# Expert products in groups of 256 rows instead of 512, rows gathered into four buffers, two inner blocks to one bank

### What does this kernel compute?

```python
def _L1_ffn_ref(hidden_states, ln_gamma, ln_beta, router_w, w1, w2):
    x = _layernorm(hidden_states, ln_gamma, ln_beta)
    tokens = x.reshape(-1, D)
    probs = jax.nn.softmax(tokens @ router_w, axis=-1)
    topw, topi = jax.lax.top_k(probs, TOP_K)               # TOP_K = 2
    topw = topw / jnp.sum(topw, axis=-1, keepdims=True)
    gates = gates.at[jnp.arange(T)[:, None], topi].set(topw)
    h = jax.nn.silu(jnp.einsum('td,edf->etf', tokens, w1))  # 192 -> 768
    y = jnp.einsum('etf,efd->etd', h, w2)                   # 768 -> 192
    out = jnp.einsum('te,etd->td', gates, y)
    return residual + out.reshape(Bz, Sz, D)
```

### Which lines change?

A group is 256 rows (two tiles) instead of 512. There are 72 groups (16384/256 = 64 and eight more), so 18,432 slots instead of 20,480, and every group still loads both weight matrices. A product of `first` has 256 moving columns instead of 512, and two blocks of the inner 768 share one PSUM bank and one activation. The transposed rows have two PSUM buffers instead of one, and the gathered rows four buffers of two tiles instead of two of four. A bank of the output belongs to a group's parity. The TensorE loop body holds four groups instead of two; the order within it stays. The tables by which the router sorts are sized for the new groups.

```diff
-GROUP_ROWS = TT * P
+SK = 2
+GROUP_ROWS = SK * P
 SLOT_GROUPS = 2 * TOKENS // GROUP_ROWS + 8
 SLOTS = SLOT_GROUPS * GROUP_ROWS
...
     M = hidden // P
-    PAIRS = SLOT_GROUPS // 2
+    FOURS = SLOT_GROUPS // 4
+    HALVES = M // 2
...
-        index = pt.sb("index", [P, 2, TT], I32)
-        index_out = pt.sb("index_out", [P, 2, TT], I32)
-        x = pt.sb("x", [P, 2, TT, D])
-        xT = pt.sb("xT", [C2, 2, 2, SEQ])
-        hid = pt.sb("hid", [P, 2, M, SEQ])
-        y = pt.sb("y", [P, 2, TT, D])
-        hid_ps = pt.ps("hid_ps", [P, 4, SEQ])
-        turned_ps = pt.ps("turned_ps", [C2, 2, SEQ])
+        index = pt.sb("index", [P, 4, SK], I32)
+        index_out = pt.sb("index_out", [P, 2, SK], I32)
+        x = pt.sb("x", [P, 4, SK, D])
+        xT = pt.sb("xT", [C2, 2, 2, GROUP_ROWS])
+        hid = pt.sb("hid", [P, 2, M, GROUP_ROWS])
+        y = pt.sb("y", [P, 2, SK, D])
+        hid_ps = pt.ps("hid_ps", [P, 4, 2, GROUP_ROWS])
+        turned_ps = pt.ps("turned_ps", [C2, 2, 2, GROUP_ROWS])
         out_ps = pt.ps("out_ps", [P, 2, SEQ])
-        gathered = [pt.sem("gathered_even"), pt.sem("gathered_odd")]
+        gathered = [pt.sem(f"gathered{n}") for n in range(4)]
...
-                    sp.wait_ge(hid_done, g * M + M)
...
                 def gather(g, c):
 
-                    pool.tensor_copy(index[:, c, :], tokens[:, bass.ds(g * TT, TT)]).then_inc(indexed, 1)
+                    pool.tensor_copy(index[:, c, :], tokens[:, bass.ds(g * SK, SK)]).then_inc(indexed, 1)
...
-                    for k in range(TT):
+                    for k in range(SK):
                         pool.indirect_dma_start(x[:, c, k, :], None, x_rows[:, :],
                                                 bass.IndirectOffsetOnAxis(ap=index[:, c, k:k + 1].bitcast(U32), axis=0)
+                def later_gather(g, c, turn):
+                    pool.wait_ge(turned_done, g - 3)
+                    pool.wait_ge(gathered[c], turn * (16 * SK))
+                    gather(g, c)
+
+                    pool.wait_ge(stored[c], pair * (16 * SK))
...
-                    pool.wait_ge(out_copied, g * 2 + 2)
...
-                def later_gather(g, c, pair):
-
-                    pool.wait_ge(turned_done, g - 1)
-                    pool.wait_ge(gathered[c], pair * (16 * TT))
-                    gather(g, c)
-
-                gather(0, 0)
-                gather(1, 1)
-                later_gather(2, 0, 1)
-                later_gather(3, 1, 1)
-                with pool.Fori(2, PAIRS) as it:
-                    for c in range(2):
-                        later_gather(it * 2 + c, c, it)
-                        scatter(it * 2 + (c - 4), c, it - 2)
-                for pair in (PAIRS - 2, PAIRS - 1):
-                    for c in range(2):
-                        scatter(pair * 2 + c, c, pair)
+                for c in range(4):
+                    gather(c, c)
+                with pool.Fori(1, FOURS) as it:
+                    for c in range(4):
+                        later_gather(it * 4 + c, c, it)
+                        scatter(it * 4 + (c - 4), c % 2, it * 2 + (c // 2 - 2))
+                for c in range(4):
+                    scatter(SLOT_GROUPS - 4 + c, c % 2, SLOT_GROUPS // 2 - 2 + c // 2)
                 for c in range(2):
-                    pool.wait_ge(stored[c], 16 * TT * PAIRS)
+                    pool.wait_ge(stored[c], 16 * SK * (SLOT_GROUPS // 2))
...
-                def turn_x(g, c, pair):
-                    pe.wait_ge(gathered[c], pair * (16 * TT) + 16 * TT)
-                    if not (isinstance(g, int) and g == 0):
-                        pe.wait_ge(turned_copied, g * 2)
+                def turn_x(g, j, turn):
+                    pe.wait_ge(gathered[j], turn * (16 * SK) + 16 * SK)
+                    if not (isinstance(g, int) and g < 2):
+                        pe.wait_ge(turned_copied, g - 1)
                     for n in range(2):
-                        for k in range(TT):
-                            last = pe.transpose(turned_ps[:, n, P * k:P * k + P], x[:, c, k, C2 * n:C2 * n + C2], idn[:, :])
+                        for k in range(SK):
+                            last = pe.transpose(turned_ps[:, j % 2, n, P * k:P * k + P], x[:, j, k, C2 * n:C2 * n + C2], idn[:, :])
-                def first(g, c, pair):
+                def first(g, j, pair):
+
+                    c = j % 2
                     pe.wait_ge(w1_in[c], pair * 16 + 16)
-                    pe.wait_ge(turned_copied, g * 2 + 2)
+                    pe.wait_ge(turned_copied, g + 1)
                     for m in range(M):
-
-                        at = (c * M + m) % 4
-                        if not (isinstance(g, int) and g * M + m < 4):
-                            pe.wait_ge(func_done, g * M + (m - 3))
+                        at = (j * HALVES + m // 2) % 4
+                        if m % 2 == 0 and not (isinstance(g, int) and g * HALVES + m // 2 < 4):
+                            pe.wait_ge(func_done, g * HALVES + (m // 2 - 3))
                         for k in range(2):
-                            last = pe.matmul(hid_ps[:, at, :], w1_sb[:, c, k, P * m:P * m + P], xT[:, c, k, :],
+                            last = pe.matmul(hid_ps[:, at, m % 2, :], w1_sb[:, c, k, P * m:P * m + P], xT[:, c, k, :],
                                              start=(k == 0), stop=(k == 1))
-                        last.then_inc(hid_done, 1)
+                        if m % 2:
+                            last.then_inc(hid_done, 1)
 
                 def second(g, c, pair):
                     pe.wait_ge(w2_in[c], pair * 16 + 16)
-                    pe.wait_ge(func_done, g * M + M)
-                    if not (isinstance(g, int) and g == 0):
-                        pe.wait_ge(out_copied, g * 2)
-                    for k in range(TT):
+                    pe.wait_ge(func_done, g * HALVES + HALVES)
+                    if not (isinstance(g, int) and g < 2):
+                        pe.wait_ge(out_copied, g - 1)
+                    for k in range(SK):
                         for m in range(M):
-                            last = pe.matmul(out_ps[:, k // 2, D * (k % 2):D * (k % 2) + D], hid[:, c, m, P * k:P * k + P],
+                            last = pe.matmul(out_ps[:, c, D * k:D * k + D], hid[:, c, m, P * k:P * k + P],
                                              w2_sb[:, c, m, :], start=(m == 0), stop=(m == M - 1))
                     last.then_inc(out_done, 1)
+
+                def four(it, last):
+                    for j in range(4):
+                        g = it * 4 + j
+                        if not (last and j == 3):
+                            first(g + 1, (j + 1) % 4, it * 2 + (j + 1) // 2)
+                        if not (last and j >= 2):
+                            turn_x(g + 2, (j + 2) % 4, it + (j + 2) // 4)
+                        second(g, j % 2, it * 2 + j // 2)
                 turn_x(0, 0, 0)
                 turn_x(1, 1, 0)
                 first(0, 0, 0)
-                with pe.Fori(0, PAIRS - 1) as it:
-                    first(it * 2 + 1, 1, it)
-                    turn_x(it * 2 + 2, 0, it + 1)
-                    second(it * 2, 0, it)
-                    first(it * 2 + 2, 0, it + 1)
-                    turn_x(it * 2 + 3, 1, it + 1)
-                    second(it * 2 + 1, 1, it)
-                first(SLOT_GROUPS - 1, 1, PAIRS - 1)
-                second(SLOT_GROUPS - 2, 0, PAIRS - 1)
-                second(SLOT_GROUPS - 1, 1, PAIRS - 1)
+                four(0, False)
+                with pe.Fori(1, FOURS - 1) as it:
+                    four(it, False)
+                four(FOURS - 1, True)
...
                         act.wait_ge(out_done, g - 1)
-                    for m in range(M):
-                        act.wait_ge(hid_done, g * M + m + 1)
-                        act.activation(hid[:, c, m, :], hid_ps[:, (c * M + m) % 4, :], ACT.Silu).then_inc(func_done, 1)
-
-                function(0, 0)
-                function(1, 1)
-                with act.Fori(1, PAIRS) as it:
-                    for c in range(2):
-                        function(it * 2 + c, c)
+                    for p in range(HALVES):
+                        act.wait_ge(hid_done, g * HALVES + p + 1)
+                        act.activation(hid[:, c, 2 * p:2 * p + 2, :], hid_ps[:, (j * HALVES + p) % 4, :, :], ACT.Silu).then_inc(func_done, 1)
...
                 def scale(g, c):
                     dve.wait_ge(turned_done, g + 1)
-
                     if not (isinstance(g, int) and g < 2):
-                        dve.wait_ge(hid_done, g * M - M)
+                        dve.wait_ge(hid_done, g * HALVES - HALVES)
+                    dve.sem_inc(scaling, 1)
                     for n in range(2):
-                        dve.tensor_scalar(xT[:, c, n, :], turned_ps[:, n, :], gamma_beta[:, n, 0:1], gamma_beta[:, n, 1:2],
-                                          ALU.mult, ALU.add).then_inc(turned_copied, 1)
```

(95 more changed lines are left out.)

### What does the profiler show before the change?

One profiled execution on the slowest core, in us unless ns is written; L12 is line 12 of the kernel. 1 busy time (PEld: TensorE's weight loads), 2 busy tenths in 40 slices (PEclk: granted clock), 3 DMA queues, 4 the chain that ended last, 5 costly groups with the idle time before them and its releaser, 6 DMA issues. The chain is left out here.

```text
span 5107.4 us, 72143 instructions
## 1 busy us (share of the span) xinstructions
PE 4093.7 (80%) x20268; PEld 2049.9 (40%) x20268; DVE 2827.9 (55%) x4896; ACT 2135.7 (42%) x4456; POOL 1237.9 (24%) x1426
## 2 busy tenths in 40 slices
PE   4669999886699998949888797999994407999992
PEld 2323333332233333432666465444442104667662
DVE  3978888649788886461444231777778401111113
ACT  2536666525366665231666221566652101111110
POOL 6730000007300000020222000222222274444430
PEclk8879999998799999965999898999996658999996
DMA  6632222105422221000010101544440003433345
GB/s 82 182 114 77 79 77 76 41 1 171 122 79 75 79 78 42 0 7 2 9 40 25 34 0 28 100 84 84 84 84 31 24 0 86 105 108 98 103 103 162
DMA packets 412753, 354.93 MB, mean 69 GB/s; under 512 B 68157, under 2 KB 370192, under 8 KB 412624
## 3 DMA queue, kind: packets, MB, share of 16 engines
q1 hardware_dynamic: 381648, 309.24, 23.3%
q0 software_dynamic: 22528, 37.85, 3.6%
q10 hardware_dynamic: 8448, 6.29, 0.4%
HBM read 246.46 MB, written 105.55 MB: 69 GB/s over the span
## 5 line engine op out<-in xcount | busy, mean ns | idle before, releaser
L796 DVE TENSOR_REDUCE att_neg_max<-att_s_ps 128x1 f32<-128x512 f32 x1536 | 995.2, 685 | 198.5 <-PE att_s_ps L610 191.3
L738 ACT ACTIVATE att_probs<-att_st_ps 128x1024 f32<-128x1024 f32 x768 | 750.0, 1016 | 407.2 <-PE att_st_ps L673 407.1
L610 PE MATMUL att_s_ps<-main_H 96*128 96x512 bf16 x1536 | 557.5, 396 | 96.8 <-DVE att_neg_max L796 61.5
L673 PE MATMUL att_st_ps<-main_H 99*128 99x512 bf16 x1536 | 461.3, 383 | 14.2 <-DMA main_H<-att_max_rows 6.7
L2571 PE MATMUL slots_hid_ps<-slots_xT,slots_w 96*128 96x512 f32 x960 | 419.3, 593 | 0.0
L654 PE MATMUL att_o_ps<-att_probs,att_v_sb 128*32 128x512 f32 x3072 | 410.9, 607 | 1.4 <-ACT att_probs L738 1.4
L2608 ACT ACTIVATE slots_hid<-slots_hid_ps 128x512 f32<-128x512 f32 x240 | 143.3, 597 | 616.4 <-PE slots_hid_ps L2571 616.4
L610 PEld LDWEIGHTS att_s_ps<-main_H 96*128 96x128 bf16 x1536 | 132.9, 97 | 609.7 <-DVE att_neg_max L796 506.2
L2582 PE MATMUL slots_out_ps<-slots_w,slots_hid 128*128 128x192 f32 x1920 | 318.7, 326 | 1.3 <-DVE slots_y L2632 1.3
L771 POOL CAST att_max_parts<-att_neg_max 128x16 bf16<-128x16 f32 x96 | 18.8, 196 | 1217.4 <-DVE att_neg_max L796 1217.4
L2582 PEld LDWEIGHTS slots_out_ps<-slots_w,slots_hid 128*128 128x128 f32 x1920 | 311.1, 190 | 2.0 <-issue 2.0
(11 more groups left out here) (309 smaller groups left out, 7024.4 us busy)
## 6 DMA issues: line engine op xcount, KB each, us to landing
slots_w<-in_L_ffn_w_dram SPq DMA_DIRECT2D x80, 576.0 KB, 5.2
main_H<-q_parts SPq DMA_DIRECT2D x576, 64.0 KB, 2.2
main_H<-k_parts SPq DMA_DIRECT2D x576, 64.0 KB, 2.2
sets_v_rep<-v_rows SPq DMA_DIRECT2D x256, 128.0 KB, 4.6
v_rows<-proj_v_sb SPq DMA_DIRECT2D x96, 256.0 KB, 3.1
att_v_sb<-v_rows SPq DMA_DIRECT2D x96, 256.0 KB, 2.8
q_parts<-main_H SPq DMA_DIRECT2D x96, 192.0 KB, 2.3
k_parts<-main_H SPq DMA_DIRECT2D x96, 192.0 KB, 2.6
```

The source lines that it names most:

```text
L610: pe.matmul(s_ps[:, m % 2, :], q_sb[0:96, s, h, P * q:P * q + P], k_sb[0:96, s, h, :], start=True, stop=True).then_inc(s_done, 1)
L673: last = pe.matmul(st_ps[:, h, :], k_sb[0:ROWS, s, h, P * t:P * t + P], q_sb[0:ROWS, s, h, :], start=True, stop=True)
L738: act.activation(probs[:, t % 2, 2 * half:2 * half + 2, :], st_ps[:, 2 * half:2 * half + 2, :], ACT.Exp, scale=SCALE).then_inc(exp_done, 1)
L796: dve.tensor_reduce(neg_max[:, s % 2, h, q:q + 1], s_ps[:, m % 2, :], AX.X, ALU.max, negate=True).then_inc(s_read, 1)
```

### How fast was the old version?

| what | value |
|---|---|
| time, median of 3 (lowest to highest) | 5107.8 us (5101.65 to 5117.0) |
| time of the profiled execution | 5109.22 us |
| its span | 5107.4 us |
| mean granted clock of TensorE over the span | 0.895 |
| TensorE matmul (PE) busy, whole span | 4093.7 us, 80% |
| stretch 4600 to 4700 us, inside the group loop | PE 100.00 us busy of 100, granted clock 1.00 |
| the same stretch: VectorE, ScalarE, GpSimd busy | 14.21, 17.91, 43.96 us |
| the same stretch: DMA | 0.35 of the 16 engines, 100 GB/s |
| `first`, all 960 matmuls | busy 419.3 us, mean 593 ns |
| `second`, all 1920 matmuls | busy 318.7 us, mean 326 ns |

### Faster or slower?

New time over old: 0.9841, so faster.

| kernel | median us (lowest to highest) | against before |
|---|---|---|
| before, beside it | 5104.73 (5101.42 to 5117.0) | |
| changed | 5027.58 (5023.15 to 5028.91) | ratio 0.9841, interval 0.9829 to 0.9853 |

The change makes the kernel 77 us faster. The profiled execution took 5028.91 us, its span is 5027.1 us against 5107.4 before.

A forecast was written before the change was run, and what follows sets the result against it. TensorE's matmuls were taken to bound the group loop. The loop saves 64 us, halved gathers and scatters 5 to 8, and 2 to 4 are given back: 5040 us, range 5024 to 5070.

The forecast's parts named there:

- fewer slots at an unchanged price per slot: Group loop: the change keeps the cost per row, and fewer padded rows are the gain.
- TensorE bounds the loop: Group loop: TensorE's matmuls run without a gap at full clock, 18.98 us a group before, 9.65 us forecast after.
- the smaller products keep the price per column: Expert matmuls: 0.84 to 0.86 ns per column, so 256 columns cost 0.215 us, with weight loads staying hidden.
- the price of the transposes: Transposing matmuls of each group in the loop: about 0.9 us before, 0.6 us forecast after.
- the loop term: Whole group loop: 40 groups cost 759 us before, 72 groups of 9.65 us cost 695 us, 64 us less.
- Start and end: Before and after the loop: the first two gathers and the last scatters halve, giving 5 to 8 us.
- Costs given back: Loop turns, semaphores and larger router tables take 2 to 4 us back.
- The feared slowdown: Loop weight loads serialise or slow each other: 12.3 us a group at worst, time near 5230 us; slower 0.09.

### Why was the prediction right in its cause and 9 us short in its size?

**The main cause: fewer slots at an unchanged price per slot.** Groups of 256 rows leave 18,432 slots instead of 20,480, because each expert's last group pads fewer than 256 rows instead of fewer than 512. TensorE bounds the loop, and a group of 256 rows takes 9.52 us, half of the 18.98 us of a group of 512 to within 0.03 us. 72 x 9.52 = 685 us against 40 x 18.98 = 759 us: 74 us, beside the 77 gained; the profiled executions show 72.3 us in the loop. Two runs show it from both sides. The changed kernel with 80 groups, as many slots as before, took 5098.35 us, 70.8 us more than with 72. The kernel before with 36 groups, as many slots as after, took 5029.78 us, 2.2 us from the changed one.

**TensorE bounds the loop, and the smaller products keep the price per column: right.** From 0.43 us for a matmul of 512 columns and 0.165 for one of 192 the forecast took 0.215 for one of 256. The latter came out at 5.18/24 = 0.216 us. PE was busy 600.00 of 600 us at granted clock 1.00 before and after.

**The step that failed: the price of the transposes.** The forecast put the four transposing matmuls of a group at 0.6 us, though it had itself read about 0.9 us for eight. It gave no reason for the part that would not halve, and no row shows one. They took 0.44 us, half of the 0.88 of before. That is 0.16 x 72 = 11.5 us too much; `first`, 5.18 us where 5.15 was forecast, takes 2 back. With 9.52 in place of 9.65 us a group the loop term becomes 74 instead of 64 us; the loop piece of the profiled executions gained 72.3. That is nearly all of the difference between the forecast gain of 68 us and the 77 measured. The forecast time of 5040 us is 12 us above the measured 5027.6; the other 3 us are its base, 5107.8 us, where the kernel before took 5104.7 beside the changed one.

**Start and end: right, with 2.1 us that it did not foresee.** The forecast gave the halved first gathers and last scatters 5 to 8 us together. The start saved 4.0 us, and the last copy and scatters, up to the last scatter's issue, 3.1. Another 2.1 us lie between that issue and the first load of the next stage, 12.0 us before and 9.9 after. The same stretch took 9.4 us in the kernel before with 36 groups and 4.7 in the changed kernel with 80, so it is not shown to come from the change. What sets it stays open.

**Costs given back: too high, as far as the traces show.** Loop turns, semaphores and router tables were put at 2 to 4 us. The router and what precedes it took 1.6 us longer, which cannot be told from the spread of that point (4233.0 to 4239.8 us over the traces of all kernels). Inside the loop no gap appeared. A cost that the forecast left out is the clock at the loop's start: the first two `first` stages took 2.8 us more than at full clock, where before it was 0.9.

**The feared slowdown, weight loads that slow each other: did not happen, and was tested.** The forecast had w1, the weights of `first`, issued 1.9 us after `first` begins and landed 5.3 us later, with about 2.4 us of the period left. That reading held: 1.65 + 5.3 = 6.95 us of 9.52, with 2.6 left (the 5.3 is from the changed kernel with 80 groups, since the trace of the changed kernel records no landing of w1). The weight loads did double per unit of time, from 64 to 127 in 600 us, and all DMA went from 105 to 165 GB/s. Yet w1 landed in 5.3 us where it was 5.5, and w2 in 4.3 where it was 4.4. With 140 of the 144 loads left out the kernel took 5026.49 us, 1.1 us less, which is within the spread. With every weight load issued twice it took 5148.91 us, slower than before the change, with w1 landing 8.6 us after its issue and TensorE waiting for it before most groups. So the risk was the right one, but it begins at more traffic than the changed kernel has: the changed kernel moves 165 GB/s, and the loop waits on weights in the run that moved 251 GB/s with 0.88 of the DMA engines busy.

**The added structures gained nothing measurable.** With the group size alone changed, and two gather buffers, one bank set for transposes, one output bank and one activation per block kept, the kernel took 5028.92 us, beside 5027.58. The changed kernel with 80 groups, 5098.35 us, was 6.7 us faster than the kernel before, which has as many slots; in the profiled executions the difference is 11.8 us, and 7.3 of it is the end stretch whose cause stays open. The shared activations save ScalarE 32 us of busy time in 600, on an engine that is busy a quarter of the time.

**How the engine's load is read.** Matmul busy time reads 600.00 of 600 before and after and could not show that anything changed. The Trainium skill, in Perfetto Trace Analysis, section Identifying the Most-Contended Engine, says to judge TensorE by its achieved share of peak arithmetic and by the weight loads' busy share instead. Here the weight loads' share rose from 0.69 to 0.93 while the price per row stayed, so in this loop a higher share by itself was no cost.

### What carries over to other kernels?

Where rows are sorted into padded groups of fixed size and the count of groups is fixed for the worst draw, the room set aside for padding is experts times group size, and on a compute-bound loop its share of the slots bounds the gain to be had. Here lowering one constant, the count of groups, measured that gain without any restructuring, at the price of room for the worst draw. Halving the group doubles the weight traffic per unit of time, so the chain from the release of a weight buffer to its landing must fit into the new period: 6.95 of 9.52 us held here, and 1.7 us a group were lost once traffic was doubled again. A median over two kinds of load can hide which of them it is; read the landing of the one that the chain waits for. Price each stage from start to start, and add a fixed part to a halved stage only where a row shows one.

### What did the runs show of the hardware?

- The step of a float32 matmul was proportional to its columns down to 128: 0.429 us at 512 (10.30/24), 0.216 at 256, 0.163 at 192 (3.90/24), 0.11 at 128 (0.44/4), all 0.84 to 0.86 ns a column at granted clock 1.00, with a weight load of 96 or 128 columns before each. A load's own duration in the records is longer than the two shortest steps, 190 ns beside 163 and 126 ns beside 110, and still no gap appears.
- In the run with every weight load issued twice, TensorE waited for weights before 52 of the 72 `first` stages. After 39 of these waits the 24 matmuls took 5.44 us at full granted clock; after twelve they took 7.13 us at a mean granted clock of 0.76, and after one 8.75 us at 0.62. The 13 waits ahead of a lower clock were 1.83 to 3.79 us long, and no shorter wait had one; but seven others of 1.85 to 2.35 us had none either, so the length of the wait alone does not decide it. A gap on TensorE can cost nearly its own length once more, and once it cost more than that (2.28 us, then 3.3 us extra). One of them, the window over the stretch after a wait of 1.83 us, columns as above:

```profile
4613.30:4620.30 7.00, 6.92 (x24) 5.79 (x25) 0.00 (x0) 1.19 (x2) 4.03 (x6) 0.76 1.03 318
```

- That stretch of 7 us moved 318 GB/s; over 600 us the same run reached 251 GB/s at 0.88 of the DMA engines.
